# Expert results stored to their tokens' rows, with four jobs moved in the scan stage

**Profile.** The page is one execution under the profiler, slowest core; times in us unless marked ns, Lnnn a source line. Parts: engine busy times, 40 slices in busy tenths (PEclk is TensorE's granted clock), DMA queues, the critical chain, the costliest instruction groups (busy, mean ns, idle before and its releaser), DMA issues. The chain is left out here.

```text
span 2870.7 us, 31008 instructions
## 1 busy us (share of the span) xinstructions
PE 2393.0 (83%) x9769; PEld 1449.5 (50%) x9769; DVE 2020.9 (70%) x2315; ACT 1720.1 (60%) x2702; POOL 1989.8 (69%) x750
## 2 busy tenths in 40 slices
PE   7578878988997898798789879877778999999940
PEld 2344544555555455555545555544455555666520
DVE  2698998998898998889899989988752111111147
ACT  4777787787788778778877877776311222121112
POOL 0999998999999899999989998999401111111146
PEclk9789889998998999999899999988879999999975
DMA  3455555556465554645555564455283111112148
GB/s 117 149 168 161 181 169 191 165 168 203 148 202 170 171 172 166 207 142 193 179 173 163 180 195 158 167 176 174 81 329 107 66 63 66 63 66 67 63 142 301
DMA packets 188605, 446.47 MB, mean 156 GB/s; under 512 B 21784, under 2 KB 21912, under 8 KB 187160
## 3 DMA queue, kind: packets, MB, share of 16 engines
q1 hardware_dynamic: 158208, 373.70, 39.2%
q0 software_dynamic: 10800, 35.40, 4.0%
q10 hardware_dynamic: 19440, 35.40, 3.2%
HBM read 400.00 MB, written 44.42 MB: 155 GB/s over the span
## 5 line engine op out<-in xcount | busy, mean ns | idle before, releaser
L975 DVE TENSOR_TENSOR_SCAN v<-ps,v 128x512 f32<-128x512 f32 x1024 | 1200.4, 1208 | 73.9 <-ACT ps L665 67.2
L465 POOL TENSOR_TENSOR v<-du,b_bc 128x2048 f32<-128x2048 f32 x256 | 1161.6, 4543 | 80.4 <-PE ps L860 59.8
L665 ACT ACTIVATE ps<-delta,a_neg 128x512 f32<-128x512 f32 x1024 | 690.3, 688 | 249.0 <-DVE v L975 246.2
L860 PE MATMUL ps<-ident,v 128*128 128x128 f32 x4096 | 562.5, 288 | 101.9 <-POOL v L473 99.0
L860 PEld LDWEIGHTS ps<-ident,v 128*128 128x128 f32 x4096 | 503.2, 149 | 263.3 <-issue 140.8
L813 PE MATMUL ps<-xn_t,w_in 128*128 128x512 f32 x1024 | 505.2, 641 | 96.3 <-DVE u L935 62.7
L983 DVE TENSOR_TENSOR v<-v,ps 128x1024 f32<-128x1024 f32 x352 | 422.0, 1199 | 45.8 <-ACT ps L673 45.7
L1226 POOL DMA_INDIRECT xg<-x_dram,got x71 | 67.3, 948 | 553.9 <-PE moe_ps L1306 470.7
L473 POOL TENSOR_TENSOR v<-v,c_bc 128x1024 f32<-128x1024 f32 x160 | 377.6, 2360 | 49.5 <-DVE v L975 49.5
L1315 PE MATMUL moe_ps<-w,xt 128*128 (+1 forms) x1200 | 373.1, 464 | 1.8 <-ACT xt L1404 1.5
L813 PEld LDWEIGHTS ps<-xn_t,w_in 128*128 128x128 f32 x1024 | 200.8, 207 | 320.7 <-issue 218.7
(11 more groups left out here) (177 smaller groups left out, 2485.5 us busy)
## 6 DMA issues: line engine op xcount, KB each, us to landing
b_bc<-bc_rows_dram SPq DMA_DIRECT2D x256, 512.0 KB, 4.4
c_bc<-bc_rows_dram SPq DMA_DIRECT2D x512, 256.0 KB, 3.7
w_in<-w_in_dram SPq DMA_DIRECT2D x128, 256.0 KB, 3.5
y_rows_dram<-y ACTq DMA_DIRECT2D x71, 256.0 KB, 2.0
w<-w_dram SPq DMA_DIRECT2D x9, 1408.0 KB, 19.5
w_f<-w_f_dram SPq DMA_DIRECT2D x42, 256.0 KB, 6.2
x_in<-x_dram SPq DMA_DIRECT2D x8, 1024.0 KB, 5.5
acc<-x_dram SPq DMA_DIRECT2D x8, 1024.0 KB, 8.0
```

The costliest lines, as they stand in the source:

```text
L465: pool.tensor_tensor(v[:, k % RING_V], du[:, GW * g:GW * (g + 1)].unsqueeze(2).to_broadcast(each), b_bc[:, k % RING_BC].unsqueeze(1).to_br ...
L665: act.activation(da_ps[s % RING_DA][:], delta[:, blk], ACT.Exp, scale=a_neg[:, blk, state:state + 1]).then_inc(da_made, 1)
L860: return pe.matmul(y_ps[tt // 2][:, (tt % 2 * GW + j) * P:(tt % 2 * GW + j + 1) * P], src[:, tt * P:(tt + 1) * P], ident[:], is_transpose= ...
L975: dve.tensor_tensor_scan(h, da_ps[s % RING_DA][:], h, 0.0, ALU.mult, ALU.add).then_inc(scanned, 1)
```

**Timings so far.**

| what | before |
|---|---|
| median of 3 runs | 2867.2 us (2866.3 to 2873.05) |
| the profiled execution | 2872.43 us, span 2870.7 us, mean granted clock 0.918 |
| PE, DVE, ACT, POOL busy, share of the span | 83%, 70%, 60%, 69% |
| PE busy in 2300 to 2500 us (expert stage) | 200.00 of 200 us, granted clock 1.00 |
| PE busy in 2740 to 2760 us, and after 2760 us | 17.52 us, none |
| DVE and POOL busy in 1000 to 1200 us (scan stage) | 181.86 and 188.36 us |
| transfers from 2757 us to the end | 29.64 MB, mean 260 GB/s, up to 418 GB/s in a slice |

**Task.**

```python
xn = rmsnorm(x) * w_norm
xs, res = split(xn @ W_in)                       # 1024 channels each
xs = silu(causal_conv(xs, conv_w, taps=4) + conv_b)
dt_r, B, C = split(xs @ W_xp)                    # 128, 16, 16
delta = softplus(dt_r @ W_dt + b_dt)
h = h * exp(delta * A) + delta * B * xs          # scan over tokens, 16 states
y = (sum(C * h) + xs * D) * silu(res)
x1 = layernorm(x + y @ W_out + x)

scores = sigmoid(x1 @ gate_w.T)                  # 8 experts
top_scores, top_idx = top_k(scores, 2)
share = 2.5 * top_scores / (sum(top_scores) + 1e-20)
y_e = (silu(x1 @ w1[e]) * (x1 @ w3[e])) @ w2[e]  # hidden 352
shared = (silu(x1 @ sw1) * (x1 @ sw3)) @ sw2
out = layernorm(x1 + sum(share * y_e) + shared)
```

**Patch.** Each sorted row now carries a goal instead of a token: the row 2 + 2 x token + choice of a table with two rows for each token and two to spare. The lists of gathers are worked out from it (halved, less one, not below zero). ScalarE still copies a result, but GpSimd stores it, indirectly, to the goals' rows, six tiles behind its gathers; rows of padding go to row 0. In the end stage SyncE loads the two rows of each token as one block of 4 KB for a token, once all stores have landed, and GpSimd only takes the powers. In the scan stage the job fin 1 goes from step 12 to 14, the norm of tiles 0 and 1 from step 8 to 9, that of tiles 2 and 3 from 10 to 11, and the silu of the second half of res from step 17 to 20.

```diff
--- before.py
+++ after.py
@@ -47,9 +47,9 @@
     9: ((("res", 7, 0),), (("xt", 0, 1),)),
     10: ((("xt", 1, 1), ("fin", 0, 0)), (("xt", 2, 1),)),
     11: ((("xt", 3, 1),), (("x1t", 0, -1), ("x1t", 1, -1))),
-    12: ((("x1t", 2, -1), ("fin", 1, 0)), (("u", 0, 1),)),
+    12: ((("x1t", 2, -1),), (("u", 0, 1),)),
     13: ((("x1t", 3, -1),), (("u", 1, 1),)),
-    14: ((), (("u", 2, 1),)),
+    14: ((("fin", 1, 0),), (("u", 2, 1),)),
     15: ((("h", 0, -1),), (("u", 3, 1),)),
     16: ((("h", 1, -1),), (("u", 4, 1),)),
     17: ((("h", 2, -1),), (("u", 5, 1),)),
@@ -78,7 +78,7 @@
 LOAD_X_AT, SQUARE_AT, X_ROOT_AT, SCALE_AT = 1, 3, 4, 7
 
 SILU_U_AT = {(17, 0): 0, (20, 1): 1}
-SILU_RES_AT = {(1, 2): 0, (17, 0): 1}
+SILU_RES_AT = {(1, 2): 0, (20, 1): 1}
 SILU_H_AT = (20, 1)
 EXP_LN = "natural_log_exp_and_others"
 SKIP_AT = {3: (1, 0), 15: (2, 0), 18: (3, 0), 26: (0, 1)}
@@ -93,7 +93,7 @@
 DELTA_AT = {9: (2, 0), 17: (3, 0), 27: (0, 1), 3: (1, 0)}
 DU_AT = {10: (2, 0), 18: (3, 0), 28: (0, 1), 4: (1, 0)}
 MEANS_AT, LN_ROOT_AT = 6, 6
-LAYERNORM_AT = {8: (0, 1), 10: (2, 3)}
+LAYERNORM_AT = {9: (0, 1), 11: (2, 3)}
 LOAD_F_AT = {8: (0, 1, 2), 16: (3,), 17: (4,), 18: (5,)}
 STORE_LOGITS_AT = 19
 STORE_X1_AT, LOAD_RE_AT, STORE_BC_AT = 12, 16, 23
@@ -109,7 +109,8 @@
 
 RING = 4
 MOE_TILES = TOPK * NTOK // P + E - 1
-LIST_ROWS = MOE_TILES * P
+
+PUT_LAG = 6
 
 
 
@@ -1067,7 +1068,7 @@
         dest = sb("dest", [P, TOPK, NT], U32)
         total = sb("total", [P, NT])
         share = sb("share", [P, TOPK, NT])
-        token = sb("token", [P, NT], U32)
+        put = sb("put", [P, MOE_TILES], U32)
 
         size = sb("size", [P, E])
         tiles = sb("tiles", [P, E])
@@ -1083,9 +1084,10 @@
         expert = sb("expert", [P, MOE_TILES], U32)
         row_i = sb("row_i", [P, P], U32)
         row = sb("row", [P, P])
-        token_f = sb("token_f", [P, NT])
+        goal = sb("goal", [P, TOPK, NT])
         list_row_i = sb("list_row_i", [P, TOPK, NT], U32)
         list_tile_i = sb("list_tile_i", [P, TOPK, NT], U32)
+        goal_i, token_i, token_f = list_row_i, slot_i, owner
         list_row = sb("list_row", [P, TOPK, NT])
         list_tile = sb("list_tile", [P, TOPK, NT])
         row_hot = yg[:].rearrange("p n c d -> p n (c d)").rearrange("p n (c i s) -> p n c i s", c=TOPK, i=LIST_PART)
@@ -1115,7 +1117,7 @@
         early_loaded, tile_hot_step, tile_hot_made, listed, list_made = (
             sem(n) for n in ("early_loaded", "tile_hot_step", "tile_hot_made", "listed", "list_made"))
 
-        gathered, x_loaded = sems("gathered"), sems("x_in")
+        gathered, x_loaded, pair_loaded = sems("gathered"), sems("x_in"), sems("pair_loaded")
         x_turned, x_copied, upped, h_made, g_made, g_turned, g_copied, downed = (
             sem(n) for n in ("x_turned", "x_copied", "upped", "h_made", "g_made", "g_turned", "g_copied", "downed"))
         y_made, y_stored = sem("y_made"), sems("y_stored", 2)
@@ -1174,13 +1176,20 @@
             sp.wait_ge(listed, LIST_PARTS)
             for q in range(EARLY):
                 sp.dma_start(early_rows[q], t["out"][q * P:(q + 1) * P, :]).then_inc(early_loaded, 16)
-            for q in range(EARLY, NT):
+            for q in range(EARLY, EARLY + RING):
                 i = q % RING
-                if q < EARLY + RING:
-                    sp.wait_ge(x_turned, KEPT + max(range(i, MOE_TILES, RING)) + 1)
-                else:
-                    sp.wait_ge(added, TOPK * (q - RING) + 1)
+                sp.wait_ge(x_turned, KEPT + max(range(i, MOE_TILES, RING)) + 1)
                 sp.dma_start(xg[:, i], t["out"][q * P:(q + 1) * P, :]).then_inc(x_loaded[i], 16)
+
+            for n in range(2):
+                sp.wait_ge(y_stored[n], 16 * ((MOE_TILES + 1 - n) // 2))
+            for q in range(NT):
+                i, at = q % RING, TOPK * (P * q + 1)
+                if q >= RING:
+                    sp.wait_ge(added, TOPK * (q - RING + 1))
+                sp.dma_start(y_pair[:, i], t["y_rows"][at:at + TOPK * P, :].rearrange("(p c) d -> p c d", c=TOPK)).then_inc(pair_loaded[i], 16)
+                if q >= EARLY + RING:
+                    sp.dma_start(xg[:, i], t["out"][q * P:(q + 1) * P, :]).then_inc(x_loaded[i], 16)
 
         @block.gpsimd
         def _(pool):
@@ -1208,12 +1217,19 @@
             then(pool.memset(one_row[:], 1.0))
             then(pool.iota(edge_i[:], pattern=[[P, NT]], base=0, channel_multiplier=0))
             then(pool.iota(slot_i[:], pattern=[[1, MOE_TILES]], base=0, channel_multiplier=0))
-            then(pool.iota(token[:], pattern=[[P, NT]], base=0, channel_multiplier=1))
+            then(pool.iota(goal_i[:], pattern=[[1, TOPK], [TOPK * P, NT]], base=TOPK, channel_multiplier=TOPK))
             then(pool.iota(row_i[:], pattern=[[1, P]], base=0, channel_multiplier=0))
             assert steps == CONSTANTS
 
 
-            pool.wait_ge(dest_made, 1)
+            def put_y(q):
+
+                pool.wait_ge(y_made, KEPT + q + 1)
+                if q > 0:
+                    pool.wait_ge(y_stored[(q - 1) % 2], 16 * ((q + 1) // 2))
+                pool.indirect_dma_start(t["y_rows"], bass.IndirectOffsetOnAxis(ap=put[:, q:q + 1], axis=0),
+                                        y[:, q % 2], None).then_inc(y_stored[q % 2], 16)
+
             pool.wait_ge(list_made, 1)
             for q in range(MOE_TILES):
                 i, r = q % RING, q // RING
@@ -1225,9 +1241,10 @@
                     pool.wait_ge(r_turned, KEPT - RING + i + 1)
                 pool.indirect_dma_start(xg[:, i], None, t["x1"],
                                         bass.IndirectOffsetOnAxis(ap=got[:, q:q + 1], axis=0)).then_inc(gathered[i], 16)
-
-            for n in range(2):
-                pool.wait_ge(y_stored[n], 16 * ((MOE_TILES + 1 - n) // 2))
+                if q >= PUT_LAG:
+                    put_y(q - PUT_LAG)
+            for q in range(MOE_TILES - PUT_LAG, MOE_TILES):
+                put_y(q)
 
             def root(n):
 
@@ -1235,14 +1252,8 @@
                 pool.wait_ge(row_vared, n + 1)
                 pool.tensor_tensor(rstd[:, own], var[:, own], minus_half[:], ALU.pow).then_inc(rooted, 1)
 
-            for q in range(NT):
-                if q >= RING:
-                    pool.wait_ge(added, TOPK * (q - RING + 1))
-                for c in range(TOPK):
-                    pool.indirect_dma_start(y_pair[:, q % RING, c], None, t["y_rows"],
-                                            bass.IndirectOffsetOnAxis(ap=dest[:, c, q:q + 1], axis=0)).then_inc(gathered[q % RING], 16)
-                if q >= END_TILES and q % END_TILES == END_TILES - 1:
-                    root(q // END_TILES - 1)
+            for n in range(NT // END_TILES - 1):
+                root(n)
             root(NT // END_TILES - 1)
 
         @block.tensor
@@ -1433,8 +1444,6 @@
                 else:
                     act.wait_ge(y_stored[n], 16 * (q // 2))
                 act.activation(y[:, n], y_ps[:], ACT.Copy).then_inc(y_made, 1)
-                act.wait_ge(y_made, KEPT + q + 1)
-                act.dma_start(t["y_rows"][q * P:(q + 1) * P, :], y[:, n]).then_inc(y_stored[n], 16)
 
             for q in range(MOE_TILES):
                 silu_h(KEPT + q, False)
@@ -1468,7 +1477,7 @@
             then(dve.tensor_copy(edge[:], edge_i[:]))
             then(dve.tensor_copy(slot[:], slot_i[:]))
             then(dve.tensor_copy(row[:], row_i[:]))
-            then(dve.tensor_copy(token_f[:], token[:]))
+            then(dve.tensor_copy(goal[:], goal_i[:]))
             dve.wait_ge(logits_scored, 1)
             for i in range(NT):
                 if i >= FIRST_KEPT:
@@ -1529,7 +1538,7 @@
                 dve.tensor_tensor(hot_tile, list_tile[:, :, own].unsqueeze(3).to_broadcast(each),
                                   slot[:].unsqueeze(1).unsqueeze(1).to_broadcast(each), ALU.is_equal).then_inc(tile_hot_step, 1)
                 dve.wait_ge(tile_hot_step, m + 1)
-                dve.tensor_tensor(hot_tile, hot_tile, token_f[:, own].unsqueeze(1).unsqueeze(3).to_broadcast(each),
+                dve.tensor_tensor(hot_tile, hot_tile, goal[:, :, own].unsqueeze(3).to_broadcast(each),
                                   ALU.mult).then_inc(tile_hot_made, 1)
 
             def owners():
@@ -1571,7 +1580,11 @@
                 copy_g(g, g == 0)
                 if LIST_PACE * g < LIST_PARTS <= LIST_PACE * (g + 1):
                     dve.wait_ge(listed, LIST_PARTS)
-                    dve.tensor_copy(got[:], list_ps[:, 0:MOE_TILES]).then_inc(list_made, 1)
+                    then(dve.tensor_copy(put[:], list_ps[:, 0:MOE_TILES]))
+                    then(dve.tensor_scalar(token_i[:], put[:], TOPK // 2, None, ALU.logical_shift_right))
+                    then(dve.tensor_copy(token_f[:], token_i[:]))
+                    then(dve.tensor_scalar(token_f[:], token_f[:], -1.0, 0.0, ALU.add, ALU.max))
+                    dve.tensor_copy(got[:], token_f[:]).then_inc(list_made, 1)
```

(4 more changed lines are left out.)

**After the run.** Change in run time: -0.46%.

The kernel after takes 2857.15 us (median of 8 runs), the kernel before, run with it, 2870.51 us (8 runs): a ratio of 0.9954, 95% interval 0.9945 to 0.9963, which is 13.4 us less by the medians. The profiled execution of the kernel after took 2862.34 us, one of the two longest of its 8, with a span of 2860.2 us against 2870.7 us before.

A forecast was written before the change was run, and what follows sets the result against it. The prediction took TensorE to bound the expert stage and VectorE the end after the change. From 2867 us it took 7 for the end and 4 for the moved jobs, giving 2856 us, range 2842 to 2869.

The forecast's parts named there:

- VectorE bounds the end after the change: End stage, after the last product: VectorE's sums, statistics, small operations and gaps set the pace, 80 us in all.
- The first sum starts no earlier: Start of the end stage: first sum still at about 2768 us, after the last indirect store lands and a block loads.
- The size of the gain in the end stage: End stage: last power at about 2848 us in place of 2853.6, up to 9 us sooner; 7 us put into the sum.
- The moved jobs, 4 us less: Scan stage: moved jobs add no work and save 4 us over eight sequences, with an uncertainty of twice that.
- Transfers fit, narrowly: End stage: the same 29.6 MB at up to about 410 GB/s take an estimated 72 us, within VectorE's 80 us.
- The sum: Whole kernel: 2867 us less 7 for the end and 4 for the moved jobs gives 2856 us.
- Stores by GpSimd in the expert stage are free: Expert stage, bound by TensorE: stores waiting for GpSimd instead of ScalarE have some 8 us per tile and cost nothing.
- The way to the other side: Scan runs dry, TensorE waits, last loads collide with output stores, end gives nothing back: 2881 us; slower had chance 0.08.

**Why the prediction came near, and which of its steps failed.**

**The main cause.** The kernel became faster because GpSimd's queue no longer sets the pace of the end stage. Before, it held eight gathers (indirect loads of the experts' results) and one power (of the last norm) for every four tiles of tokens; the change made the gathers into plain loads by SyncE. One such round in GpSimd's timeline of the kernel before:

```profile
2830.25 1.04 POOL L1236 TENSOR_TENSOR rstd<-var,minus_halves 128x4 f32<-128x4 f32 x1
2831.48 1.01 POOL L1242 DMA_INDIRECT w<-y_rows_dram,dest  x1 [0.19 <-issue]
2832.79 1.04 POOL L1242 DMA_INDIRECT w<-y_rows_dram,dest  x1 [0.30 <-issue]
...
2840.98 0.96 POOL L1242 DMA_INDIRECT w<-y_rows_dram,dest  x1 [0.31 <-issue]
2841.96 1.04 POOL L1236 TENSOR_TENSOR rstd<-var,minus_halves 128x4 f32<-128x4 f32 x1
```

That is 11.7 us for four tiles; in the kernel after VectorE needs 9.65 us for them (powers start at 2783.16, 2792.78 and 2802.42). From the first sum to the last power it is 96.3 us before and 78.6 us after. The first sum comes 1.3 us later after the last product (9.1 against 7.8 us), and the stage, from the last product's end to the end of the kernel, falls from 112.4 to 95.9 us. It is the same in two more kernels within 0.4 us: 112.7 with only the scan stage's jobs moved, 95.5 with only the end changed. With the end stage changed alone the kernel took 2855.39 us against 2870.22 (0.9947, interval 0.9934 to 0.9961). With half the gathers and as many bytes it took 2855.65 us (0.9956); with the 4 KB blocks split into rows of 2 KB it kept its gain (2856.29 us, 0.9952); with only the powers taken off GpSimd, and a multiplication on VectorE in their place, it gained 8.3 us by the medians (2864.76 against 2873.04, 0.9971, interval 0.9957 to 0.9985) and 5.7 in the stage. So with the powers gone about half of the whole gain, by the medians, or two thirds, by the stage, still hangs on the gathers. The trace before shows the loss elsewhere, as 16.1 us of VectorE's waiting for the power and hardly any for gathered rows; it is the queue that holds the power back, for with the powers off it VectorE waits for rows.

**VectorE bounds the end after the change: right.** The prediction added 48 us of sums, 22 of statistics, 7 of small operations and 3 of gaps to 80 us; measured are 78.6.

**The first sum starts no earlier: right.** The last indirect store is issued at 2766.63, 2.3 us after the last product, since it waits for the one before it; it lands after 3.16 us, and the first block after another 3.59 us.

**The size of the gain in the end stage: the step that failed.** The prediction took the power at 2853.63 us for the last, set 2848 against it, which is 5.6 us, and put 7 us into its sum ("up to 9" has no working). That power was the seventh of eight. The chain shows the eighth at 2862.34 us as "POOLq", behind a piece of 7.66 us called "issue", in which GpSimd waits for VectorE's last variances. Set against 2862.4, the prediction's own 2848 would have given 14 us. The other 2 us of the 16.5 measured lie in the 78.6 us in place of 80, and in a first sum 9.1 us after the last product in place of the prediction's 9.7. A count of the powers (eight, four tiles each) would have shown it.

**The moved jobs, 4 us less: no gain, and perhaps a loss.** The change puts four jobs of the scan stage into later steps, and the prediction expected 4 us less from it. Alone they took 2873.39 us against 2870.22, 1.0008 of before (interval 0.9999 to 1.0017): some 2 us lost, or nothing. They did take the waits for TensorE in front of VectorE's products with the silu from 16.5 to 5.1 us, and two of its waits for ScalarE fell by 15 us together. But VectorE's scans then waited for GpSimd's next product, 35.6 us in place of 5.1. GpSimd was as late as TensorE there: at the place looked at it goes through its operations without a gap, and in both kernels the scans go on 4.62 us after the scan before, when its product is made. GpSimd's own waits in the scan stage, 122.9 us before and 124.6 with the moves, did not shrink. The prediction counted both engines as "about 91% busy" and weighed only ScalarE's stretches; GpSimd is the fuller of the two, 188.36 of 200 us against VectorE's 181.86 between 1000 and 1200 us. Which of the four moves costs the rest was not tried.

**Transfers fit, narrowly: right for five of eight groups of tiles.** From the sixth group of four tiles on, the kernel after takes 9.8 to 10.3 us for four tiles instead of 9.65, with the DMA engines busy all the time at 411 GB/s (2820 to 2840 us). Over the last three groups that is 1.3 us, and VectorE's waits for loaded rows there are 0.8. The Trainium skill, "HBM Reference", section "Specifications (TRN2)", says that a core streaming alone measures well above its share of 358 GB/s, about 425 GB/s; the 411 GB/s of this trace agree.

**The sum.** 2867 - 7 - 4 = 2856 us was near the 2857.15 measured by luck, because misses cancel: the end gave 9.5 us more than was put down, the moves gave nothing in place of 4 and perhaps took 2, and the kernel before was 3 us slower over all its runs (2870.51 us) than in the three the forecast started from (2867.2).

**Stores by GpSimd in the expert stage are free: right.** From the first gather to the last product it is 584.2 us before and 584.3 after, with TensorE busy 200.00 of 200 us in both.

**The way to the other side: not taken.** The prediction's case for a slower kernel, 2881 us, had the scan run dry for 2 us in each sequence, TensorE wait in the scan stage, and loads and stores collide so that the end gives nothing back. The moves cost 4.9 us at the most by their interval, and full transfers cost 1.3. The figure is not the sum of its pieces either: 2 us in each of eight sequences alone make 2883 from 2867.

**What to carry to other kernels.**

Count what one queue must issue for one round of work, gaps and bystanders included, and set it against the round of the engine that it feeds: here eight gathers of 1044 ns, eight gaps of 0.30 us and a power, 11.7 us in the round above, against 9.65 us of VectorE. A wait for the last thing in such a queue is charged to that thing by the profile, here the power, when what fills the queue ahead of it is as much to blame. An indirect access can be moved to the side where its queue has time: the stores had 8 us for each tile, the gathers 1.5 for each. Before a wait is counted as a gain, look at what stands right behind it on the same engine, as another producer may be just as late.

**What the runs showed of the hardware.**

- An indirect transfer of 128 rows of 2 KB holds GpSimd for 1.04 us in the end stage (0.94 at the least, 1.4 at times) and 0.30 us pass before the next. In the expert stage, where the DMA engines are 20% busy, such a gather takes 0.945 us, so most of the time is there without full transfers. SyncE's queue issues a contiguous 512 KB in 0.32 us and ScalarE's a 256 KB store in 0.34. The Trainium skill, "DMA: Bandwidth & Descriptors", section "Issuing engine by pattern", gives indirect transfers to GpSimd and simple ones to SyncE, and calls the latter path generally faster; these rows agree.
- GpSimd's power took 1.04 us as a rule before and 1.48 us after (mean 1040 and 1418 ns), where VectorE is busy 19 of 20 us beside it. The last of the eight, for which VectorE waits idle, took 1.01 us; before, VectorE stood waiting for the power while it ran. The cause was not tried; in the kernel after the power stands off the path, with 74.0 us of waiting before the eight.
- At full load the form of the loads may matter a little: the last three groups of four tiles took 10.5 to 10.6 us with rows of 2 KB (one profiled execution), and 9.8 to 10.4 us with blocks of 4 KB (one of each of two kernels).
